# Base rows of the pair products read from a PSUM bank, first products in buffers of their own, early stores on two queues

## The diff under test

Three things. From group 1 on, ScalarE copies the base rows (`base`, later `base6`) into a PSUM bank, `base_ps`, and VectorE's pair products read them there; the bank is won by putting the `g_ps` products into `l3_ps`, with a wait on `y_kept`. The first group's products go into free buffers (`first_pairs`, in `xd` and `scaled`) rather than over the shifted rows, so that the loads for group 1 no longer wait for `l1_done`. The stores of laps 1 to 3, the store of `ep` and the load of `e_bd` of chunk 0 are issued by ScalarE's queue; later loads of a group begin with the base rows.

```diff
+        first_pairs = [xd[:, t].rearrange("p t m -> p (t m)") for t in range(GPC)]
+        first_pairs += [raw[:, (3 * KT * M + n * COLS):(3 * KT * M + (n + 1) * COLS)] for n in range(KT - GPC)]
...
-        g_ps = ctx.enter_context(nc.psum_tensor("g_ps", [P, 512], F32))
+        base_ps = ctx.enter_context(nc.psum_tensor("base_ps", [P, 512], F32))
...
             def load_base(G):
 
                 sp.wait_ge(et_stored[G % GPC], 32 * (G // GPC + 1))
-                if G > 0:
-                    sp.wait_ge(pairs_ok, KT * (G - 1) + FULL)
+                if G == 1:
+                    sp.wait_ge(pairs_ok, FULL)
+                elif G > 1:
+                    sp.wait_ge(base_kept, 2 * (G - 2) + 1)
...
             def load_part(G, h):
...
-                if G == 1:
-                    sp.wait_ge(l1_done, t1)
...
             def load_left(G):
 
                 if G > 0:
                     sp.wait_ge(pairs_ok, KT * G)
-                if G == 1:
-                    sp.wait_ge(l1_done, KT)
+                if G > 1:
+                    sp.wait_ge(base_kept, 2 * (G - 2) + 2)
...
-            store_laps(0, 0)
+            store_laps(sp, 0, 0)
             sp.wait_ge(eblk_zero, 1)
             load_base(0)
-            load_part(0, 0)
-            store_ep(0)
-            load_part(0, 1)
-            load_part(0, 2)
+            for h in range(len(PARTS)):
+                load_part(0, h)
             load_left(0)
-            load_e(0)
-            for gi in range(1, GPC):
-                store_laps(0, gi)
-            for h in range(len(PARTS)):
-                load_part(1, h)
+            load_part(1, 0)
+            load_part(1, 1)
             load_base(1)
+            load_part(1, 2)
             load_left(1)
...
                 if G + 2 < GROUPS:
+                    load_base(G + 2)
                     for h in range(len(PARTS)):
                         load_part(G + 2, h)
-                    load_base(G + 2)
                     load_left(G + 2)
...
+            def keep_base(G):
+
+                act.wait_ge(base_in, 32 * (G + 1))
+                act.wait_ge(pairs_ok, KT * G)
+                nc.scalar.copy(base_ps[:], base[:]).then_inc(base_kept, 1)
+
+            def keep_base6(G):
+
+                act.wait_ge(left_in, 32 * LEFT_A * (3 * G + 1))
+                act.wait_ge(pairs_ok, KT * G + FULL)
+                nc.scalar.copy(base_ps[0:R6, :], base6[0:R6, :]).then_inc(base_kept, 1)
...
             keep_ep(0)
+            store_laps(act, 0, 1)
+            store_ep(act, 0)
...
+            load_e(act, 0)
+            store_laps(act, 0, 2)
+            store_laps(act, 0, 3)
             keep_x1_hi(0)
+            keep_base(1)
...
                     if G + 1 < GROUPS and 1 <= s <= KT:
                         keep_pair_hi(G + 1, s - 1)
+                    if G + 1 < GROUPS and s == FULL:
+                        keep_base6(G + 1)
                     if G + 1 < GROUPS and s == KT + 1:
                         keep_x1_hi(G + 1)
+                        if G + 2 < GROUPS:
+                            keep_base(G + 2)
...
-            def form_pairs(G, t, to):
+            def form_first_pairs(t):
 
                 if t == 0:
-                    dve.wait_ge(base_in, 32 * (G + 1))
+                    dve.wait_ge(base_in, 32)
...
+                nc.vector.tensor_tensor(first_pairs[t][0:r, :], (base if t < FULL else base6)[0:r, :],
+                                        shifted[0:r, t, :], ALU.mult).then_inc(pairs_ok, 1)
+
+            def form_pairs(G, t):
+
+                if t == 0:
+                    dve.wait_ge(base_kept, 2 * (G - 1) + 1)
...
-                r = LEFT if G == 0 and t == FULL else rows_of(t)
-                nc.vector.tensor_tensor(to[0:r, :], (base if t < FULL else base6)[0:r, :], shifted[0:r, t, :],
+                r = rows_of(t)
+                nc.vector.tensor_tensor(pair_ps[0:r, :], base_ps[0:r, :], shifted[0:r, t, :],
                                         ALU.mult).then_inc(pairs_ok, 1)
...
                 if q == 0:
                     pe.wait_ge(eblk_in, 16 * SB8 * (c + 1))
+                    if c > 0:
+                        pe.wait_ge(y_kept, c)
...
-                nc.tensor.matmul(l1_ps[:], w0_s[0:r, t * M:(t + 1) * M], shifted[0:r, t, :],
+                nc.tensor.matmul(l1_ps[:], w0_s[0:r, t * M:(t + 1) * M], first_pairs[t][0:r, :],
                                  start=(t == 0), stop=(t == KT - 1)).then_inc(l1_done, 1)
...
-                    layer3_g(c, n, g_ps, GPC * c + n // TPG + 1, True)
+                    layer3_g(c, n, l3_ps, GPC * c + n // TPG + 1, True)
```

More of the change, by code:

```diff
@@ L246, in build @@
         ep_ready, ep_stored, e_in, eblk_in = sem("ep_ready"), sem("ep_stored"), sem("e_in"), sem("eblk_in")
-        base_in, left_in = sem("base_in"), sem("left_in")
+        base_in, left_in, base_kept = sem("base_in"), sem("left_in"), sem("base_kept")
         shifted_in = [sem(f"shifted_in{h}") for h in range(len(PARTS))]
@@ L263, in build, with store_laps, store_ep, load_e @@
         y_done, y_kept, y_out = sem("y_done"), sem("y_kept"), sem("y_out")
+        def store_laps(queue, c, gi):
+            rows = e_next[BPG * gi:BPG * (gi + 1), c % 2]
+            lap = et_dram[c, gi].rearrange("f (b d) -> b f d", d=D)
+            queue.dma_start(lap[:, 0:F, :], rows).then_inc(et_stored[gi], 16)
+            queue.dma_start(lap[:, F:LAPS, :], rows[:, 0:LAPS - F, :]).then_inc(et_stored[gi], 16)
+        def store_ep(queue, c):
+            queue.wait_ge(ep_ready, c + 1)
+            if c >= 2:
+                queue.wait_ge(eblk_in, 16 * SB8 * (c - 1))
+                queue.wait_ge(e_in, 16 * (c - 1))
+            queue.dma_start(e_dram[c % 2], ep[:].rearrange("p d f -> p (d f)")).then_inc(ep_stored, 16)
+        def load_e(queue, c):
+            queue.wait_ge(ep_stored, 16 * (c + 1))
+            if c >= 2:
+                queue.wait_ge(fma_done, FMAS * GPC * (c - 1))
+                queue.wait_ge(act_scaled, SCALED * GPC * (c - 1))
+            queue.dma_start(e_bd[:, c % 2], e_dram[c % 2].rearrange("(q p) f -> p q f", p=P)).then_inc(e_in, 16)
         block = ctx.enter_context(nc.Block())
@@ L280, in _ @@
             sp.dma_start(dense_sb[0:DENSE, :], dense_t).then_inc(dense_in, 16)
[L282 to L287, removed]
             def lap_rows(G, at, dims):
@@ L327, in load_left @@
                                  ).then_inc(left_in, 16)
[L329 to L343, removed]
             def load_eblk(c):
@@ L386, in _ @@
                     for n in range(GPC):
-                        store_laps(c + 1, n)
+                        store_laps(sp, c + 1, n)
                 if G + 2 < GROUPS:
+                    load_base(G + 2)
                     for h in range(len(PARTS)):
                         load_part(G + 2, h)
-                    load_base(G + 2)
                     load_left(G + 2)
@@ L395, in _ @@
                 if gi == 2 and c + 1 < CHUNKS:
-                    store_ep(c + 1)
-                    load_e(c + 1)
+                    store_ep(sp, c + 1)
+                    load_e(sp, c + 1)
             sp.wait_ge(y_kept, CHUNKS)
@@ L545, in old_new_g @@
                 if c > 0 and 0 <= L - OLD_G < 2:
-                    keep_g(c - 1, 12 + 2 * (L - OLD_G) + n, g_ps)
+                    keep_g(c - 1, 12 + 2 * (L - OLD_G) + n, l3_ps)
                 if 0 <= L - NEW_G < 6:
-                    keep_g(c, 2 * (L - NEW_G) + n, g_ps)
+                    keep_g(c, 2 * (L - NEW_G) + n, l3_ps)
             for G in range(GROUPS):
@@ L567, in _ @@
                         keep_ep(c + 1)
-            for q, bank in zip(range(12, QS), (g_ps, pair_ps, l2_ps[:, 0, :], l2_ps[:, 1, :])):
+            for q, bank in zip(range(12, QS), (base_ps, pair_ps, l2_ps[:, 0, :], l2_ps[:, 1, :])):
                 keep_g(CHUNKS - 1, q, bank)
@@ L636, in _ @@
                     nc.vector.tensor_tensor(w0_s, w0_a, w0_b, ALU.add).then_inc(w0_sum, 1)
-            def form_pairs(G, t, to):
+            def form_first_pairs(t):
                 if t == 0:
-                    dve.wait_ge(base_in, 32 * (G + 1))
+                    dve.wait_ge(base_in, 32)
+                if t < FULL:
+                    h = [t < t1 for _, t1 in PARTS].index(True)
+                    dve.wait_ge(shifted_in[h], 32)
+                else:
+                    dve.wait_ge(left_in, 32 * LEFT_A)
+                r = P if t < FULL else LEFT
+                nc.vector.tensor_tensor(first_pairs[t][0:r, :], (base if t < FULL else base6)[0:r, :],
[3 more added lines that the diff above has]
+                    dve.wait_ge(base_kept, 2 * (G - 1) + 1)
                 if t < FULL:
@@ L645, in form_pairs @@
                 else:
+                    dve.wait_ge(base_kept, 2 * (G - 1) + 2)
                     dve.wait_ge(left_in, 32 * LEFT_A * (3 * G + 1))
-                r = LEFT if G == 0 and t == FULL else rows_of(t)
```

(9 more changed lines are left out.)

## What the kernel has to compute

```python
e = stack([tbl_f[ids[:, f]] for f in range(39)], axis=1)     # B x 39 x 16
x0 = xk = e
for W in (f0, f1, f2):
    g = xk.shape[1]
    z = einsum('bfd,bgd->bfgd', x0, xk).reshape(b, f * g, d)
    xk = einsum('bpd,pm->bmd', z, W)
    outs.append(xk)
z = concatenate(outs, axis=1).sum(-1)                        # B x 384
h = concatenate([z, dense_ctx], axis=1)
h = maximum(h @ W_top1 + b_top1, 0)
h = maximum(h @ W_top2 + b_top2, 0)
y = h @ W_top3
```

## Baseline

| | before |
|---|---|
| median of 3 runs | 730.7 us (730.1 to 731.68) |
| the profiled execution's own time | 729.52 us |
| its span | 727.7 us |
| granted TensorE clock, mean share | 0.97 |
| TensorE matmul busy | 656.4 us (90%) |
| VectorE busy | 612.7 us (84%) |
| ScalarE busy | 473.6 us (65%) |
| GpSimd busy | 565.4 us (78%) |
| chain that ended last | PE 61%, DVE 22%, issue 11%, DMA 3% |

### One profiled run, no edit

The page is one execution under the profiler, slowest core; times in us unless marked ns, Lnnn a source line. Parts: engine busy times, 40 slices in busy tenths (PEclk is TensorE's granted clock), DMA queues, the critical chain, the costliest instruction groups (busy, mean ns, idle before and its releaser), DMA issues.

```text
span 727.7 us, 11194 instructions
## 1 busy us (share of the span) xinstructions
PE 656.4 (90%) x2967; PEld 515.9 (71%) x2967; DVE 612.7 (84%) x1538; ACT 473.6 (65%) x1500; POOL 565.4 (78%) x523
## 2 busy tenths in 40 slices
PE   5466988888998999999898999999998999999978
PEld 4235866666776887787676887787776878887757
DVE  5945999999989899998989898998989898987540
ACT  3504856668886775666886776667886766756750
POOL 6876997969989998979879998977677576766540
PEclk9678999999999999999999999999999999999989
DMA  8297622143222232035121232035221322000000
GB/s 275 41 184 219 219 61 74 30 90 104 62 72 61 77 75 65 12 52 144 60 73 61 78 74 63 13 38 153 62 72 58 84 64 67 6 1 1 1 1 0
DMA packets 70662, 53.69 MB, mean 74 GB/s; under 512 B 55043, under 2 KB 57204, under 8 KB 70262
## 3 DMA queue, kind: packets, MB, share of 16 engines
q1 hardware_dynamic: 66278, 51.87, 25.6%
q0 software_dynamic: 4320, 1.11, 2.0%
HBM read 49.67 MB, written 3.28 MB: 73 GB/s over the span
## 4 chain that ended last, share of the span: by engine, by line
PE 61%; DVE 22%; issue 11%; DMA 3%; SPq 1%; ACT 1%; DVEq 0%
PE l_ps L814 15%; PE l_ps L816 14%; PE l_ps L815 14%; DVE xd L690 13%; PE l_ps L833 4%; PE g_ps L825 4%; DVE pl L656 3%; DVE pair_ps L648 2%; PE l_ps L792 2%; PE l_ps L794 2%; PE l_ps L793 2%; DVE xd L705 2%; PE l_ps L916 1%; DMA w<-in_small 1%; PE l_ps L866 1%
## 5 line engine op out<-in xcount | busy, mean ns | idle before, releaser
L503 ACT ACTIVATE scaled<-l_ps,e_bd 128x128 f32<-128x128 f32 x1280 | 348.8, 386 | 84.0 <-PE l_ps L816 79.3
L690 DVE SCALAR_TENSOR_TENSOR xd<-l_ps,e_bd,xd 128x128 f32<-128x128 f32 x1152 | 328.6, 342 | 53.5 <-PE l_ps L816 48.1
L442 POOL TENSOR_TENSOR scaled<-scaled 128x512 f32<-128x512 f32 x192 | 256.5, 1358 | 88.8 <-ACT scaled L503 88.0
L814 PE MATMUL l_ps<-w1h,x1h 128*128 128x512 f32 (+1 forms) x640 | 282.1, 441 | 37.4 <-DVE xd L690 35.9
L816 PE MATMUL l_ps<-w1h,x1l 128*128 128x512 f32 (+1 forms) x640 | 250.1, 391 | 0.0
L815 PE MATMUL l_ps<-w1l,x1h 128*128 128x512 f32 (+1 forms) x640 | 249.9, 390 | 0.0
L814 PEld LDWEIGHTS l_ps<-w1h,x1h 128*128 128x128 f32 x640 | 121.3, 189 | 83.7 <-DVE xd L690 55.6
L416 POOL DMA_INDIRECT e_next<-in_tbl,idx_all x135 | 144.3, 1069 | 28.3 <-issue 15.6
L648 DVE TENSOR_TENSOR pair_ps<-base,shifted 128x512 f32<-128x512 f32 (+1 forms) x105 | 140.0, 1333 | 9.7 <-DMA base<-et_dram 6.6
L816 PEld LDWEIGHTS l_ps<-w1h,x1l 128*128 128x128 f32 x640 | 120.8, 189 | 25.8
L815 PEld LDWEIGHTS l_ps<-w1l,x1h 128*128 128x128 f32 x640 | 121.5, 190 | 20.6
(11 more groups left out here) (78 smaller groups left out, 386.1 us busy)
## 6 DMA issues: line engine op xcount, KB each, us to landing
shifted<-et_dram SPq DMA_DIRECT2D x48, 468.0 KB
base<-et_dram SPq DMA_DIRECT2D x16, 234.0 KB
base<-et_dram SPq DMA_DIRECT2D x92, 40.0 KB
shifted<-et_dram SPq DMA_DIRECT2D x92, 40.0 KB
gs<-in_f SPq DMA_DIRECT2D x1, 2496.0 KB
w<-in_f SPq DMA_DIRECT2D x1, 2496.0 KB, 9.5
e_next<-in_tbl,idx_all POOLq DMA_INDIRECT x135
shifted<-et_dram SPq DMA_DIRECT2D x48, 44.0 KB
```

The costliest lines, as they stand in the source:

```text
L442: nc.gpsimd.tensor_tensor(s[step + 1], s[step], s[step + 1], ALU.add).then_inc(pool_added, 1)
L503: last = nc.scalar.activation(scaled[:, 2 * ja + tt, i * M:(i + 1) * M], l2_ps[:, 2 + tt, i * M:(i + 1) * M], ACT.Copy, scale=e[:, FOFF[j] ...
L690: nc.vector.scalar_tensor_tensor(out=acc, in0=y, scalar=e_col, in1=acc, op0=ALU.mult, op1=ALU.add).then_inc(fma_done, 1)
L814: nc.tensor.matmul(y, xh, w1h[:, rows], start=True, stop=False)
```

## Timing with the edit

Change in run time: -4.0%.

The changed kernel takes 701.95 us (median of 4 runs, 700.0 to 702.25) against 730.4 us before (4 runs beside it). The ratio is 0.9602, 95% interval 0.9574 to 0.963: 28.5 us faster. The profiled execution took 700.0 us, its span is 698.2 us, the mean granted clock 0.971 (0.97 before).

What follows compares the result with a forecast made beforehand. TensorE was taken to set the pace where the change acts, with VectorE keeping it waiting. The sum was 730.7 - 21 (waits) + 3 (copies) - 5 (start won) + 2 (start lost), about 710 us, range 699 to 723.

Steps and rivals of the forecast that it cites:

- copies and products: Layer 2: 21 us of TensorE's waits won by shorter pair products, less 3 us for ScalarE's copies; 18 us net.
- the start: Kernel start: 5 us won as group 1's loads no longer wait for the first contraction, 2 us lost; 3 us net.
- Products at 0.68 us: VectorE's 105 pair products: 1333 ns down to about 0.68 us with base rows in PSUM, 69 us less work.
- Half to two thirds of TensorE's 35.9 us of waits won: TensorE's idle time before layer-2 units, put down to VectorE's multiply-adds: 18 to 24 us won, 21 in the sum.
- ScalarE's 30 copies: Base-row copies on ScalarE: about 0.62 us each, 18 us in all, mostly in idle time; 3 us charged.
- The loss: At the start: 2 us lost because early stores share the DMA engines with the first loads.
- The gain: At the start: 5 us won of VectorE's 6.6 us idle, as group 1's loads no longer wait.
- The way to a slower end: Early stores delay first products by 3 x 2.42 us, ScalarE's copies become TensorE's wait: about 738 us; slower 0.07.

## Afterwards

### Why the prediction was right

It forecast 710 us, 20.7 us faster, in a range of 699 to 723; 701.95 us was measured, 28.5 us faster. The direction was right, and so was the path: shorter products, and with them fewer waits of TensorE for VectorE. Why a product took 1333 ns the prediction did not say: it compared two means, of an instruction with two SBUF operands and of one with an operand in PSUM, and GpSimd does not occur in it. That the remedy fitted the cause was in part luck. Both gains were forecast too small, 18 us net for copies and products (22.3 measured) and 3 us net for the start (6.7 measured), so the time came out near the lower end of the range.

The main cause: VectorE's pair products, with both operands in SBUF, waited for GpSimd's adds, and with the base rows in PSUM they do not. The product fell from 1333 to 698 ns, and TensorE's idle time ahead of its layer-2 units from 37.4 to 14.5 us. With ScalarE's copy put into an SBUF tile instead, all else as changed, the products took 1321 ns again and the kernel 731.89 us, no faster than before (731.01). With GpSimd's adds cut to 64 columns in the kernel before, the products took 707 ns from SBUF, and the kernel 692.38 us. The page "SBUF — State Buffer" of the Trainium skill, section "Who interferes with whom", says that an instruction of VectorE with two SBUF inputs contends with one of GpSimd that reads SBUF, and that one with at most one SBUF input, outside the two-port modes, does not; by that rule the trace agrees (689 to 700 ns for all 105).

Point by point:

- Products at 0.68 us, 69 us less on VectorE: right for the products (66.7 us), but VectorE's busy time fell by 50.1 us only. The 15 joins of layer 2 (`xd + xp`), still with two SBUF operands, now wait more: 28.1 us instead of 16.7, since they meet more of GpSimd's adds.
- Half to two thirds of TensorE's 35.9 us of waits won, taken as 21 us: the size was about right, for copies and start together. These waits are 12.9 us after, 23.0 less; with the copies into PSUM and the old start (first stores, loads and products as in the kernel before) they are 20.0 us, 15.9 less, while the kernel gained 22.3 us. In its 14 middle groups (from the split of group 1's layer-1 result, VectorE's subtraction that leaves the low part, to that of group 15's) the time fell from 566.1 to 544.0 us: 17.4 us of it is idle time of TensorE, and 4.7 us is TensorE's busy time (534.95 to 530.22 us), which the prediction did not count.
- ScalarE's 30 copies charged with 3 us: too much. With the copies into SBUF these 14 groups took 568.0 us and 566.1 without, so about 1.9 us, by one profiled execution of each. With them into PSUM and the start left as it was, the kernel took 708.68 us: copies and products together bring 22.3 us, where 18 were forecast.
- The start, 5 us won and 2 lost: mis-sized too. It is worth 6.7 us on top of the copies (708.68 to 701.95 us), not 3. Part of that is that with the old start the first copy stands between the load and the first product (the copy at 64.50 us, the product at 65.12 us); against the kernel before, the split of group 1's layer-1 result comes 5.2 us earlier (84.5 against 89.7 us). The loss was about right: the first store of `et_dram` takes 2.35 us longer (4.77 against 2.42 us), and the first layer-1 result is split 1.3 us later (52.44 against 51.16 us). The gain was sized by VectorE's 6.6 us of idle time alone. That wait also let TensorE run dry, and a lower clock followed: before, its mean granted clock was 0.72 from 62.1 to 72.0 us, a mix of its two levels (1.00 is 2.4 GHz, 0.50 is 1.2 GHz); after, it was 1.00 from 60 to 75 us, with TensorE busy throughout. Group 0, from the split of its layer-1 result to that of group 1's, fell from 38.5 to 32.1 us. It takes both parts: with the new start and slow products (the copy in SBUF) it was 37.3 us, with the old start and fast products 40.2 us.
- The way to a slower end, early stores holding up the first products by 7.3 us and ScalarE taking over as what TensorE waits for, so that nothing is won: it did not come about. The first product came 2.8 us later (42.97 against 40.20 us), and ScalarE's share in TensorE's waits stayed small (2.0 us of weight loads in the list of waits).

Not won: 17.3 us more go when GpSimd's adds are cut to 64 columns in the changed kernel (684.65 us), which leaves its 15 joins 10.2 us instead of 28.1. GpSimd's own busy time falls too (538.8 to 268.7 us), and the chain that ended last puts 6% of the changed kernel's span on GpSimd, which was not in that chain before; how much of the 17.3 us is the joins' wait and how much GpSimd's own pace is not shown apart. About half of it is one stall: group 2 takes 41.6 us after the change and 32.7 us with short adds. There a join took 6.98 us, TensorE idled 6.45 us, and then ran at a granted clock of 0.50, the lower of its two levels, for 5.7 us (stretch, length, busy us of PE, PEld, DVE, ACT, POOL, granted clock, DMA share, GB/s):

```profile
134.70:143.60 8.90, 2.45 (x12) 1.66 (x10) 8.90 (x10) 3.11 (x11) 8.90 (x10) 0.75 0.67 93
143.60:149.30 5.70, 5.70 (x14) 4.44 (x14) 4.55 (x13) 0.78 (x2) 0.20 (x1) 0.50 0.53 173
```

Not foreseen, and not shown to come from the change: the last stretch, from the last but one join on, is 2.4 us shorter in the profiled execution (28.8 against 31.2 us), at a mean granted clock of 0.94 against 0.84. It varies from kernel to kernel with that clock: 30.0 us at 0.89 with the copy in SBUF and with the old start, which have the changed code there, and 29.4 us at 0.88 in the kernel before with short adds, which has the old code. So the spans of the profiled executions differ by 29.5 us, a little more than the medians: 5.2 us up to the split of group 1's layer-1 result, 21.8 us in the 14 middle groups (566.1 to 544.3 us), and 2.5 us behind them.

### What to carry to other kernels

Where VectorE's instruction of one shape has a wide spread of durations (689 to 4044 ns here), compare its least with its mean, and look at what GpSimd does in the long ones. If both operands lie in SBUF, a copy of one into a free PSUM bank by an engine that has time can be worth more than it costs: 30 copies, at about 2 us, won 22 us here. Then look for the instructions that still read two SBUF operands, for the same wait can move to them (here 11 us more in 15 joins).

### What the runs showed of the hardware

- The wait can outlast one instruction of GpSimd. The join began at 134.73 us and lasted 6.98 us, through the rest of six adds of about 1.25 us that followed one another. The same stall, 7.05 us, came back in group 2 when the kernel had the copies but the old start. Before, the longest join was 1.78 us; it began at 152.72 us, beside only two adds (150.96 to 153.96 us). The page "SBUF — State Buffer" of the Trainium skill, section "SBUF: two separate sides", says that whoever starts first holds the shared pair for the whole instruction; by that rule a wait of one add was to be expected, and the measurement differs, at six. Why no turn came between the adds was not tried.
- GpSimd's indirect gathers did not slow the products: in the kernel before, the seven of the first group took 683 to 693 ns among gathers, from two SBUF operands.
- An idle stretch of 6 to 7 us on TensorE was followed by 5.7 to 10 us at a mean granted clock between 0.50 and 0.72, at the start (before, and with the old start) as in group 2, so a stall cost more than its length: 6.45 us of idle time in group 2 stand for most of the 8.9 us by which the group was longer.
